# The second norm is applied a turn later, and the down product of the first feed-forward runs turned

## What was changed

The down product holds the weights still and runs the 164 tokens: six products for output features 0 to 127, and for features 128 to 191 three pairs, each half in 64 partitions of the bank, which hold partial sums. ScalarE copies the result (ffnT) out of PSUM. After proj0, TensorE turns it back: a transpose per token half for the first 128 features, and a product with a stack of two 64x64 identities, which also adds the two partial sums. VectorE adds that bank (ffn, now bank 4) to h where it did before. Apart from this, VectorE applies the second norm of batch i no longer at the end of turn i, but in turn i+1 just ahead of the first norm of the next batch.

```diff
@@ -72,7 +73,7 @@
         + [("scores0_1", 0, 0), ("probs1T_4", 3, 3), ("probs1T_5", 3, 4), ("x2T", 1, 7), ("x1T", -1, 6), ("att1", 3, 5),
            ("probs0T_0", 0, 3), ("probs0T_1", 0, 4)]
         + [("scores1_0", 2, 0), ("probs0T_2", 0, 3), ("probs0T_3", 0, 4), ("hid_a", 1, 6), ("hid_b", 1, 7), ("proj1", 3, 5)]
-        + [("scores1_1", 2, 0), ("att0", 0, 5), ("ffn", 1, 6), ("proj0", 0, 7), ("x4T", 3, 5)]
+        + [("scores1_1", 2, 0), ("att0", 0, 5), ("ffnT", 1, 6), ("proj0", 0, 7), ("ffn", 1, 4), ("x4T", 3, 5)]
         + [("scores1_2", 2, 0), ("q0", -1, 6), ("k0", -1, 7), ("v0", -1, 5), ("v1", 2, 3), ("x3T", 1, 4), ("logits", 3, 6)])
 PLACE = {name: n for n, (name, _, _) in enumerate(USES)}
 
@@ -112,6 +113,7 @@
     h_by_batch = h[:, :, :].rearrange("p (b t) d -> p b t d", t=2)
     ident = con[:, C_IDENT:C_IDENT + 128]
     ones = con[:, C_ONES:C_ONES + 128]
+    stacked = con[:, C_STACK:C_STACK + 64]
     mask_bf = sb("mask_bf", [HT, 4 * HT], BF16)
     ident_bf = sb("ident_bf", [HT, HT], BF16)
     logits = sb("logits", [HT, NT, E])
@@ -186,6 +188,7 @@
     var_eps = [cut(HT, 2) for _ in range(4)]
     rstd = [cut(HT, 2) for _ in range(4)]
     hid = cut(128, FM, T)
+    ffT = cut(128, 2 * T)
     batch_end = cur[0]
 
     patches = cut(128, PK, B * NPATCH)
@@ -974,18 +977,28 @@
                 if runs(i, 0):
                     weigh0()
                 if runs(i, 1):
-                    b = free("ffn")
+                    b = free("ffnT")
                     have(pe, "hid_a", at)
-                    for t in range(2):
-                        for m in range(FM):
-                            if t == 0 and m == 3:
-                                have(pe, "hid_b", at)
-                            op = mm(b[0:HT, t * D:(t + 1) * D], hid[:, m, t * HT:(t + 1) * HT],
-                                    ffn_out_s[:, m, :], start=(m == 0), stop=(m == FM - 1))
-                    op.then_inc(full["ffn"], 1)
+                    for m in range(FM):
+                        if m == 3:
+                            have(pe, "hid_b", at)
+                        mm(b[:, 0:T], ffn_out_s[:, m, 0:128], hid[:, m, :], start=(m == 0), stop=False)
+                    for m in range(3):
+                        for half in range(2):
+                            op = mm(b[64 * half:64 * half + 64, T:2 * T], ffn_out_s[:, m + 3 * half, 128:D],
+                                    hid[:, m + 3 * half, :], start=False, stop=(m == 2))
+                    op.then_inc(full["ffnT"], 1)
                 if runs(i, 0):
                     have(pe, "att0", at)
                     project("proj0", att0, wo_s)
+                if runs(i, 1):
+                    have(pe, "ffnT", at)
+                    b = free("ffn")
+                    for t in range(2):
+                        tr(b[0:HT, t * D:t * D + 128], ffT[:, t * HT:(t + 1) * HT], ident)
+                        op = mm(b[0:HT, t * D + 128:(t + 1) * D], ffT[:, T + t * HT:T + (t + 1) * HT], stacked,
+                                start=True, stop=True)
+                    op.then_inc(full["ffn"], 1)
                 if runs(i, 3):
                     wait(pe, x_made[3], at(-2))
                     turn("x4T", x4, free("x4T"))
@@ -1175,6 +1188,8 @@
                         embed(n)
                 if runs(i, 3):
                     take_probs("probs1T_1", p1T_unit(1), probs_bank("probs1T_1"), at)
+                if runs(i, 1):
+                    norm_apply(1, i - 1, at(0))
                 if runs(i, -1):
                     norm_apply(0, i + 1, at(2))
                 if runs(i, 2):
@@ -1248,8 +1263,6 @@
                 if runs(i, -1):
                     need(dve, "k0", at)
                     take_k0(bank_of("k0"))
-                if runs(i, 0):
-                    norm_apply(1, i, at(1))
                 if runs(i, 2):
                     need(dve, "v1", at)
                     mine = "p (j two d) -> p j two d"
@@ -1353,6 +1366,8 @@
                         op.then_inc(taken[name], 1)
                 if runs(i, 2):
                     exps1(1, at)
+                if runs(i, 1):
+                    take("ffnT", ffT, bank_of("ffnT")[:, 0:2 * T], at)
                 if runs(i, 3):
                     take("x4T", x4T.rearrange("p c t -> p (c t)"), bank_of("x4T")[:, 0:2 * T], at)
                 if runs(i, 2):
@@ -1675,6 +1690,7 @@
     c[:, C_BASE:C_BASE + 128] = np.repeat(np.arange(G) * GROUP_SLOTS, TOPK * GT)
     c[:, C_HALF:C_HALF + 8] = -0.5
     c[:, C_ROW:C_ROW + GT] = (GT * (G - 1) + np.arange(GT))[None, :] * HT + p[:, None]
+    c[p, C_STACK + p % 64] = 1.0
     return c
```

More of the change, by code:

```diff
@@ L65 @@
 C_HALF = C_BASE + 128
-C_ROW = C_HALF + 8
+C_STACK = C_HALF + 8
+C_ROW = C_STACK + 64
 C_ALL = C_ROW + 8
```

## The program it belongs to

```python
h = concatenate([patch_embedding(x), txt], axis=1)          # 32 x 164 x 192
h = h + L0_attn(layernorm(h))                               # 6 heads
def _L0_ffn_ref(x, in_weight, in_bias, out_weight):         # hidden 768
    h = jax.nn.gelu(jnp.einsum('td,hd->th', xt, in_weight) + in_bias, approximate=False)
    out = jnp.einsum('th,ho->to', h, out_weight)
h = h + L0_ffn(layernorm(h))
h = h + L1_attn(layernorm(h))                               # 12 heads, causal
h = h + L1_moe(layernorm(h))                                # 8 experts, top 2
```

## The kernel as it stood

| what | before |
|---|---|
| time, median of 3 | 1644.56 us |
| the profiled execution's own time | 1645.62 us |
| its span in the trace | 1643.8 us |
| TensorE (PE) busy | 1529.9 us, 93% |
| VectorE (DVE) busy | 861.8 us, 52% |
| ScalarE (ACT) busy | 893.7 us, 54% |
| window 502 to 533 us: PE, DVE, ACT, POOL busy | 30.34, 23.35, 23.64, 12.26 of 31 us |
| down product (L983), first start in two turns | 502.29 and 532.60 us |
| four transposes of x4T (L727) | 0.45 us |

### Profiler output for the unedited kernel

How to read it: one execution, slowest core, us unless ns; L and a number is a source line. 1 busy time by engine, 2 the same in 40 slices (tenths; PEclk the granted TensorE clock), 3 DMA queues, 4 the chain that set the end, 5 groups by cost and what they waited for, 6 DMA issues and landing times. The chain is left out here.

```text
span 1643.8 us, 39940 instructions
## 1 busy us (share of the span) xinstructions
PE 1529.9 (93%) x14640; PEld 1331.3 (81%) x14640; DVE 861.8 (52%) x2514; ACT 893.7 (54%) x3339; POOL 763.1 (46%) x692
## 2 busy tenths in 40 slices
PE   6799999999999999999999997779888999999996
PEld 6678888888888888888888886568778999999896
DVE  2367787787777777777877867543120212210101
ACT  1357777778778778677777783422222232323232
POOL 0123343343344343433433432515676877876456
PEclk9689999999999999999999997769898999999998
DMA  8994000000000000000000000264232333333322
GB/s 252 178 223 157 1 0 0 0 0 0 0 0 0 0 0 0 0 0 0 0 0 0 0 2 1 54 180 133 67 73 68 95 73 81 88 79 80 87 50 42
DMA packets 102489, 84.77 MB, mean 52 GB/s; under 512 B 33840, under 2 KB 96390, under 8 KB 102437
## 3 DMA queue, kind: packets, MB, share of 16 engines
q1 hardware_dynamic: 62860, 58.44, 14.3%
q0 software_dynamic: 33024, 16.67, 5.4%
q10 hardware_dynamic: 6552, 8.95, 1.7%
HBM read 40.02 MB, written 42.95 MB: 50 GB/s over the span
## 5 line engine op out<-in xcount | busy, mean ns | idle before, releaser
L1317 ACT ACTIVATE arena<-bank,arena 82x82 f32<-82x82 f32 (+1 forms) x768 | 265.0, 369 | 77.1 <-DVE arena L1100 77.1
L663 POOL TENSOR_TENSOR arena<-arena 82x492 f32<-82x492 f32 x180 | 178.6, 1005 | 211.2 <-DVE arena L1110 211.2
L1291 ACT ACTIVATE arena<-bank 82x492 f32<-82x492 f32 (+2 forms) x350 | 169.0, 530 | 187.4 <-PE bank L850 126.4
L1526 PE MATMUL bank<-arena 128*104 128x192 f32 x1536 | 265.2, 329 | 0.0
L1526 PEld LDWEIGHTS bank<-arena 128*104 128x104 f32 x1536 | 245.4, 170 | 15.8 <-issue 15.8
L1506 PE MATMUL bank<-arena 128*128 128x208 f32 (+1 forms) x1536 | 235.4, 354 | 0.0
L650 POOL TENSOR_TENSOR arena<-arena,con 82x2 f32<-82x2 f32 x128 | 89.1, 696 | 290.7 <-DVE arena L1066 290.7
L1506 PEld LDWEIGHTS bank<-arena 128*128 128x128 f32 (+1 forms) x1536 | 203.7, 193 | 17.0 <-issue 16.6
L544 POOL DMA_INDIRECT slots_in<-arena,to_slot_g x128 | 180.9, 1413 | 50.8 <-issue 49.8
L1443 POOL DMA_INDIRECT arena<-slots_out,from_slot_g x112 | 164.9, 1473 | 40.7 <-issue 37.9
L1570 DVE SCALAR_TENSOR_TENSOR arena<-arena,h 82x192 f32<-82x192 f32 x56 | 19.6, 409 | 282.2 <-DMA arena<-slots_out,from_slot_g 282.2
(11 more groups left out here) (133 smaller groups left out, 2468.2 us busy)
## 6 DMA issues: line engine op xcount, KB each, us to landing
slots_in<-arena SPq DMA_DIRECT2D x1, 10088.0 KB, 62.7
arena<-slots_in SPq DMA_DIRECT2D x64, 157.6 KB
slots_out<-arena SPq DMA_DIRECT2D x1, 9984.0 KB, 89.5
slots_out<-arena ACTq DMA_DIRECT2D x56, 156.0 KB
arena<-in_wi SPq DMA_DIRECT2D x16, 384.0 KB, 5.9
arena<-in_wo_moe SPq DMA_DIRECT2D x8, 576.0 KB, 8.0
out<-arena SPq DMA_DIRECT2D x14, 240.0 KB
arena<-in_patchesT SPq DMA_DIRECT2D x2, 1296.0 KB, 10.9
```

The source lines that it names most:

```text
L663: op = P.tensor_tensor(rows, rows, inv, ALU.mult)
L1291: A(dst, src, ACT.Copy).then_inc(taken[name], 1)
L1317: op = A(dst[:, hd, :], bank[r][0:HT, n * w:(n + 1) * w], ACT.Exp, bias=nmax1[:, t, hd:hd + 1], accum_out=sum1[:, t, hd:hd + 1])
L1526: op = mm(y_banks[e % 2][0:CT, t * D:(t + 1) * D], hidT[e % 2][:, m, t * CT:(t + 1) * CT], wo_moe_s[e][:, m, :], start=(m == 0), stop=(m = ...
```

## On the chip

New time over old: 1.0039, so close to no change.

The changed kernel takes 1650.37 us (median of 5 runs) where the kernel before, run beside it, takes 1643.94 us (median of 5 too): ratio 1.0039, 95% interval 1.0023 to 1.0055, so 6.4 us slower. The profiled execution has a span of 1650.8 us against 1643.8 us. The prediction of 1660 us named the right side, and the time lies in its range, but the loss of some 16 us that it summed is two and a half times the measured one.

What follows compares the result with a forecast made beforehand. The prediction took TensorE's work, busy nearly all of a 30.3 us turn, and the in-order queues of VectorE and ScalarE as bounds; about 0.5 us more per turn over 32 turns, 16 us, gave 1660 us, range 1630 to 1674.

Steps and rivals of the forecast that it cites:

- the turned product saves TensorE 0.6 to 0.7 us a turn: Down product on TensorE: 4.13 us before, 3.4 us turned with the turn back, so about 0.6 to 0.7 us less per turn.
- TensorE starts x4T 0.3 us late: After proj0, ScalarE's copy of ffnT keeps TensorE waiting until 507.2, and it starts x4T about 0.3 us late.
- VectorE reaches the end of the turn about 1.1 us late: VectorE's sum starts near 507.95 instead of 506.84; proj0's sum and the third maximum follow, its queue about 1.1 us late.
- the stall at the first probability transposes goes: With the second norm gone from in front of v1, TensorE's stall of 0.34 us at the first probability transposes goes.
- the norm's work comes back and makes the maximum of the next turn 0.5 to 0.8 us late, and TensorE with it,: Moved norm lands before VectorE's gapless maximum at 520.29: it, exponentials and copies start 0.5 to 0.8 us late; TensorE waits.
- The sum: All terms of a turn together: about 0.5 us more per turn, over 32 turns 16 us; slower had chance 0.62.
- The way in which it was to end faster: VectorE's delay is absorbed, product's saving and removed stall stay: about 0.6 us less per turn, 1626 us; faster 0.3.

## Looking back

### Why the direction was right and the sum too large

The change is a gain and a loss. Moving the second norm alone takes the kernel from 1643.23 to 1624.67 us. The turned down product gives all of that back and more, and the main cause of the 6.4 us is the way in which it does: not TensorE's work, but VectorE's sum of its result, which starts 5.48 us after the down product's start in place of 4.55 us, since the result first goes through ScalarE's copy and TensorE's way back. With that sum freed of its wait, and all work of the turned product kept, the kernel took 1625.01 us. With the old product, the moved norm and the sum held back to 5.46 us by a wait alone, it took 1650.57 us, against 1650.37 us for the change itself. A late sum is thus both needed and enough for the loss, about 0.8 us per turn (30.61 against 29.82 us).

Point by point, with times of a turn counted from the down product's start:

- **That the turned product saves TensorE 0.6 to 0.7 us a turn** held as a sum of work. The products run in 1.95 and 1.06 us (forecast 2.8 us together) and the way back takes 0.51 us (forecast 0.6 us), against 4.13 us. The Trainium skill, TensorEngine Tiling (Array Packing), section Tiling Modes, lists 128x64 as a mode of two tiles and says that different tiles can load weights and multiply in parallel. The trace agrees, since the half-width products take 1.06 us for as many instructions as the full-width ones take 1.95 us.
- **That TensorE starts x4T 0.3 us late** missed: it starts as before, after 5.28 against 5.27 us. TensorE waited 0.32 us for VectorE's copy of att0, and the way back began right when ScalarE's copy was done (510.96 and 0.44 us give 511.40; it began at 511.46). The saving was spent there, and no more than the saving.
- **That VectorE reaches the end of the turn about 1.1 us late** was right in kind: the third maximum is 0.94 us late (7.91 against 6.97 us). But the forecast let TensorE pay nothing for it at that place, and gave no reason. It pays 0.50 us there: the third exponentials and the copy of q0 on ScalarE follow the maximum, the logits use q0's bank, and they and the scores behind them start late (x4T to the scores 6.70 against 6.20 us).
- **That the stall at the first probability transposes goes** was right: 0.41 us less between scores and transposes (0.73 against 1.14 us). It is the larger part of the 0.5 us a turn that the norm's move gives by itself (29.82 against 30.31 us).
- **That the norm's work comes back and makes the maximum of the next turn 0.5 to 0.8 us late, and TensorE with it,** was the step that failed. In the changed kernel that maximum is 0.30 us late (18.30 against 18.00 us), and TensorE loses 0.20 us there. The forecast set the work that comes back against a queue without a gap, and did not reckon how much earlier that queue gets there. At its old place the norm cost VectorE 1.35 us and a wait of 0.27 us. Without them VectorE begins the first maximum of the next turn, ahead of the two norms, after 12.80 us against 13.03 us before, in spite of the late sum (519.49 less 506.69 and 515.32 less 502.29), and even so it has stood idle for 0.36 us there, waiting for TensorE's late scores. The two norms together then take 1.76 us where the first alone took 1.23 us, so 0.53 us more. With the norm moved alone they take 1.44 us, 0.21 us more, and the same maximum is 0.49 us early. The norm's new place thus makes nothing late by itself; what is left of the 0.30 us comes with the late sum. The moved work is also smaller than the work taken away: the mean of the norm instructions between 199 and 926 us falls from 528 ns (192 of them) to 395 ns (198) when the norm alone is moved.
- **The sum.** Forecast were +0.3 us at x4T, nothing at the turn's end, -0.34 us at the transposes and +0.5 to 0.8 us in the next third, together about +0.5 us. Measured were +0.01, +0.50, -0.41 and +0.20 us, together +0.30 us. The forecast then took 32 turns, while the whole difference of the spans lies in 24. Without the step that failed its other terms cancel (+0.3 and -0.34 us), so the right direction was partly luck: it rested on a loss at the norm, and the loss came at the turn's end, where none was reckoned.
- **The way in which it was to end faster**, 0.6 us less per turn and 1626 us, needed VectorE's delay to be absorbed. The kernel whose sum doesn't wait tried this condition: it takes 1625.01 us and gains 0.5 us a turn, but no more than the moved norm brings alone; the product's saving, which the forecast counted in, brings nothing.

What stays open: why the product's saving and its costs at att0 and on the way back come out equal to 0.01 us. The trace shows the two waits, but no run took one of them away. That the norm's instructions are dear where GpSimd works beside them is read from the traces; no run took GpSimd's work away.

### What to carry to other kernels

A busy share of 98% on TensorE doesn't make its work the limit: here 1.1 us less of product, with 0.5 us of way back and a wait of 0.3 us behind it, brought nothing, and 0.9 us more before one sum on another engine cost 0.8 us a turn. Before a result is sent by another engine's copy and back, ask which in-order queue takes it, at what moment that queue gets there, and what stands behind it. A change in two parts should be tried in its parts: one of these was worth 1.1%, and the other hid it.

### What was not expected of the hardware

**TensorE's clock fell behind short waits.** In the kernel with the turned product alone (norm at its old place), TensorE waits 0.35 us for q0 and 0.77 us for v1 within 2.3 us, and is busy for 3.48 of 4.60 us. In the next 3.6 us the granted clock is 0.54, close to the lower level of 1.2 GHz, and a group of eight matmuls takes 2.20 in place of 1.29 us; then it is back at 0.99. This befell seven of some 26 turns, each 1.2 us longer. The others took 31.34 to 31.36 us, and one of them shows the same two waits, 0.35 us before 529.16 and 0.77 us before 531.42, with the clock at 1.00 behind them; what decides between the turns is not shown. In the kernel before and in the changed one, whose waits are shorter, all steady turns keep 1.00. The Trainium skill, TensorE: Matmul & The Clock Gate, section Part 1: The HAM clock gate, says that a monitor sets the clock by how busy the array has lately been; the trace agrees so far as the fall comes right behind a stretch with waits, here each under 1 us.

**A norm beside GpSimd took twice as long.** The timeline of the kernel before:

```profile
510.49 0.66 DVE L1072 TENSOR_SCALAR arena<-h,arena 82x192 f32 x2
...
512.96 1.01 POOL L663 TENSOR_TENSOR arena<-arena 82x492 f32<-82x492 f32 x1
```

Two of these instructions take 0.66 us at 510.49, and 1.35 us at 513.03, where GpSimd's multiplication runs from 512.96 to 513.97. Of these two the first takes 1.06 us and ends just behind GpSimd's; the second takes 0.37 us. The Trainium skill, SBUF — State Buffer, section SBUF: two separate sides, says that VectorE, when its instruction runs in a two-port mode, and GpSimd contend for a shared pair of ports, which the one that starts first holds for its whole instruction while the other is blocked; the trace agrees with it here, though it doesn't show the mode. It shows the same at 517.12 with 1.23 us, where GpSimd is at work too, and at the norm's new place: in the changed kernel GpSimd's addition to h runs from 521.20 to 522.06, and the first of the four norm instructions (521.29) takes 0.89 us; with the norm moved alone it overlaps less with that addition and takes 0.57 us.
